# Low-rank products of the feed-forward part issued as array tiles: B of four fc blocks in row groups of 32, the proj middle in column groups of 32

## The edit

The product of the fc middle is written four times over, to partitions 0, 32, 64 and 96 (A is laid out 128 columns wide). B of the four fc blocks of a db lies in the four row groups of 32 of one 128-column block, and its four products are issued one behind the other into the four banks of the four fc blocks, each with a tile position in another row group, after the 8 weight products of all four blocks. One semaphore increment at the end of the four takes the place of one per block. The proj middle is split over four column groups of 32: product fb goes to group fb % 4, so the middle comes out as four partial sums on 128 partitions, and B of proj is laid out four times to add them. The bias of proj stands in three rows, now made on one partition and placed by DMA, and the rows of ones in the proj middle come from the bias operand of its evacuation.

```diff
@@ -80,11 +80,12 @@
     w_wk = din("w_wk", [C, C]); w_wv = din("w_wv", [C, C]); w_wr = din("w_wr", [C, C])
     w_wo = din("w_wo", [C, C])
     w_wfc = din("w_wfc", [FF, C]); w_wpj = din("w_wpj", [FF, C])
-    w_afc = din("w_afc", [128, CB * R]); w_apj = din("w_apj", [128, FB * R])
-    w_bfcB = din("w_bfcB", [R, FF]); w_bpjB = din("w_bpjB", [R, C])
+    w_afc = din("w_afc", [128, CB * 128]); w_apj = din("w_apj", [128, FB * 32])
+    w_bfcB = din("w_bfcB", [4 * R, C]); w_bpjB = din("w_bpjB", [R, C])
     w_bpj = din("w_bpj", [1, C])
     eye_f = din("eye_f", [128, 128]); eye_b = din("eye_b", [128, 128], BF16)
     ones1 = din("ones1", [1, 128])
+    ones3 = din("ones3", [128, 1])
 
     def scratch(name, shape):
         return nc.dram_tensor(name, shape, BF16, kind="Internal").ap()
...
@@ -99,13 +100,14 @@
         wpj = sb("wpj", [128, FB * 1024], BF16)
         xld = sb("xld", [128, 2048])
         xnn = sb("xnn", [128, 4096], BF16)
-        afc = sb("afc", [128, CB * R], BF16)
-        apj = sb("apj", [128, FB * R], BF16)
+        afc = sb("afc", [128, CB * 128], BF16)
+        apj = sb("apj", [128, FB * 32], BF16)
         mid = sb("mid", [128, 512], BF16)
         mid2 = sb("mid2", [128, 512], BF16)
         s_eyef = sb("s_eyef", [128, 128])
         s_eyeb = sb("s_eyeb", [128, 128], BF16)
         s_ones = sb("s_ones", [1, 128])
+        s_ones3 = sb("s_ones3", [128, 1])
         vec = sb("vec", [128, 72])
         ew = sb("ew", [128, 8])
         vw = sb("vw", [128, 8])
...
@@ -245,7 +247,7 @@
                     e.wait_ge(a_T, 4 * (i + 1))
                     for cb in range(CB):
                         o = cb * XW + 2
-                        t = e.matmul(p[0:16, :], afc[:, cb * 16:(cb + 1) * 16],
+                        t = e.matmul(p, afc[:, cb * 128:(cb + 1) * 128],
                                      xn_ct[:, o:o + 512], start=(cb == 0), stop=(cb == 7))
                     t.then_inc(pe_mid, 1)
 
...
@@ -267,20 +269,26 @@
                         e.wait_ge(v_sg, 8 * (i - 1) + 7 + db)
                     product(bank_v(db), slab(slab_v(i, db)), xv, 512, 0, pe_w)
 
-                def expand(i, fb):
-                    p = open_a(use_fc(i, fb))
-                    w = slab(slab_fc(i, fb))
-                    for cb in range(CB):
-                        o = cb * XW + 2
-                        t = e.matmul(p, w[:, cb * 128:(cb + 1) * 128],
-                                     xn_ct[:, o:o + 512], start=(cb == 0), stop=False)
-                    t.then_inc(pe_w, 1)
-                    if fb == 0:
+                def expand(i, db):
+
+                    for fb in range(4 * db, 4 * db + 4):
+                        p = open_a(use_fc(i, fb))
+                        w = slab(slab_fc(i, fb))
+                        for cb in range(CB):
+                            o = cb * XW + 2
+                            t = e.matmul(p, w[:, cb * 128:(cb + 1) * 128],
+                                         xn_ct[:, o:o + 512], start=(cb == 0), stop=False)
+                        t.then_inc(pe_w, 1)
+                    if db == 0:
                         e.wait_ge(a_A, use_mid(i) + 1)
                         if i == 0:
-                            e.wait_ge(q_B, 32)
-                    e.matmul(p, bfc[:, fb * 128:(fb + 1) * 128], mid[:, :],
-                             start=False, stop=True).then_inc(pe_fc, 1)
+                            e.wait_ge(q_B, 16 * 8)
+                    for j in range(4):
+                        t = e.matmul(bank_a(use_fc(i, 4 * db + j)),
+                                     bfc[32 * j:32 * j + 32, db * 128:(db + 1) * 128],
+                                     mid[32 * j:32 * j + 32, :], start=False, stop=True,
+                                     tile_position=(32 * j, 0))
+                    t.then_inc(pe_fc, 1)
 
                 def project(i, g):
                     tb, half = g // 2, g % 2
...
@@ -297,17 +305,20 @@
                     if g == 0:
                         e.wait_ge(a_A, use_mid2(i) + 1)
                         if i == 0:
-                            e.wait_ge(g_bias, 7)
+                            e.wait_ge(q_hml, 16 * 3)
                     e.matmul(bank_a(use_pj(i, g)), mid2[:, tb * 128:(tb + 1) * 128],
                              bpj[:, half * 512:(half + 1) * 512],
                              start=False, stop=True).then_inc(pe_pj, 1)
 
                 def middle2(i):
                     p = open_a(use_mid2(i))
+
                     for fb in range(FB):
-                        t = e.matmul(p[0:16, :], apj[:, fb * 16:(fb + 1) * 16],
+                        j = fb % 4
+                        t = e.matmul(p[32 * j:32 * j + 32, :], apj[:, fb * 32:(fb + 1) * 32],
                                      h[:, fb * 512:(fb + 1) * 512],
-                                     start=(fb == 0), stop=(fb == FB - 1))
+                                     start=(fb < 4), stop=(fb >= FB - 4),
+                                     tile_position=(0, 32 * j))
                     t.then_inc(pe_mid2, 1)
 
                 def output(i, g):
...
@@ -340,14 +351,12 @@
                 for tb in range(2, 4):
                     turn(0, tb)
                 e.wait_ge(q_a, 32)
-                e.wait_ge(g_ms, 5)
                 for i in range(NCH):
                     middle(i)
                     receive(i)
                     for db in range(8):
                         key_value(i, db)
-                        for fb in range(4 * db, 4 * db + 4):
-                            expand(i, fb)
+                        expand(i, db)
                     ahead = i + 1 < NCH
                     project(i, 0)
                     if ahead:
...
@@ -661,14 +670,13 @@
                 e.wait_ge(v_qd, ALL_STAGED)
                 for tb in range(4):
                     turned(0, tb)
-                e.wait_ge(g_ms, 5)
                 for i in range(NCH):
                     ahead = i + 1 < NCH
                     e.wait_ge(pe_mid, i + 1)
                     if i > 0:
-                        e.wait_ge(pe_fc, FB * i)
-                    e.activation(out=mid[0:16, :], in_=bank_a(use_mid(i))[0:16, :],
-                                 func=AF.Copy, scale=scl[0:16, 2:3]).then_inc(a_A, 1)
+                        e.wait_ge(pe_fc, 8 * i)
+                    e.activation(out=mid[:, :], in_=bank_a(use_mid(i)),
+                                 func=AF.Copy, scale=scl[:, 2:3]).then_inc(a_A, 1)
                     for db in range(8):
                         e.wait_ge(pe_w, slab_r(i, db) + 1)
                         if i > 0 and db == 0:
...
@@ -683,10 +691,10 @@
                             deviation(i + 1, db // 4)
                         terms(i, db)
                         for fb in range(4 * db, 4 * db + 4):
-                            e.wait_ge(pe_fc, FB * i + fb + 1)
+                            e.wait_ge(pe_fc, 8 * i + db + 1)
                             if i == 0 and fb == 0:
 
-                                e.wait_ge(g_bias, 7)
+                                e.wait_ge(q_hml, 16 * 3)
                             if i > 0 and fb == 0:
                                 e.wait_ge(pe_pj, 8 * i)
                             e.activation(out=h[:, fb * 512:(fb + 1) * 512],
...
@@ -697,8 +705,8 @@
                     if ahead:
                         turned(i + 1, 0)
                     e.wait_ge(pe_mid2, i + 1)
-                    e.activation(out=mid2[0:16, :], in_=bank_a(use_mid2(i))[0:16, :],
-                                 func=AF.Copy, scale=scl[0:16, 5:6]).then_inc(a_A, 1)
+                    e.activation(out=mid2[:, :], in_=bank_a(use_mid2(i)), func=AF.Identity,
+                                 scale=scl[:, 5:6], bias=s_ones3[:, 0:1]).then_inc(a_A, 1)
                     if ahead:
                         turned(i + 1, 1)
                     gate(i, 0)
...
@@ -714,12 +722,6 @@
             def _(e):
                 e.dma_start(out=afc[:, :], in_=w_afc[:, :]).then_inc(q_a, 16)
                 e.dma_start(out=apj[:, :], in_=w_apj[:, :]).then_inc(q_a, 16)
-                e.memset(mid[:, :], 0.0).then_inc(g_ms, 1)
-                e.wait_ge(g_ms, 1)
-                e.memset(mid2[:, :], 0.0).then_inc(g_ms, 1)
-                for j, row in enumerate((32, 64, 96)):
-                    e.wait_ge(g_ms, 2 + j)
-                    e.memset(mid2[row:row + 1, :], 1.0).then_inc(g_ms, 1)
 
                 for src, dst, done in ((w_wr, wr_s, q_cr), (w_wk, wk_s, q_ck),
                                        (w_wv, wv_s, q_cv)):
...
@@ -727,37 +729,32 @@
                         e.dma_start(out=dst[b * 128:(b + 1) * 128, :],
                                     in_=src[b * 128:(b + 1) * 128, :]).then_inc(done, 16)
                 e.wait_ge(v_qd, ALL_STAGED)
-                e.wait_ge(g_ms, 5)
                 e.memset(bfc[:, :], 0.0).then_inc(g_pad, 1)
                 e.wait_ge(g_pad, 1)
                 e.memset(bpj[:, :], 0.0).then_inc(g_pad, 1)
```

(83 more changed lines are left out.)

## What the kernel has to compute

```python
xn = layernorm(x)                              # x: (16, 4096, 1024)
# recurrent part
xk, xv, xr = mixes of xn and xn shifted by one time step
k, v, r = xk @ Wk.T, xv @ Wv.T, xr @ Wr.T
s = (sigmoid(r) * wkv(time_decay, time_first, k, v)) @ Wo.T   # wkv: scan over time
# feed-forward part, R = 16, Wq = 8-bit fake quantisation of W, per tensor
def qat_lora_linear(x, W, b, A, B):
    return x @ Wq.T + b + 2 * ((x @ A.T) @ B.T)
h = gelu(qat_lora_linear(xn, W_fc, b_fc, A_fc, B_fc))         # 4096 wide
f = qat_lora_linear(h, W_proj, b_proj, A_proj, B_proj)        # 1024 wide
y = x + s * silu(f)
```

## The kernel as it stood

| | us |
|---|---|
| median of 3 runs | 3311.37 (3309.19 to 3711.0) |
| the profiled execution, its own time | 3305.66 |
| its span, slowest core | 3304.1 (cores 3297.0 to 3304.1) |
| TensorE busy with matmuls | 2975.4 (90%), 14086 instructions |
| VectorE busy | 1966.0 (60%) |
| ScalarE busy | 1503.8 (46%) |
| mean granted TensorE clock, by core | 0.996 to 1.000 |

### Profiler output for the unedited kernel

How to read it: one execution, slowest core, us unless ns; L and a number is a source line. 1 busy time by engine, 2 the same in 40 slices (tenths; PEclk the granted TensorE clock), 3 DMA queues, 4 the chain that set the end, 5 groups by cost and what they waited for, 6 DMA issues and landing times.

```text
span 3304.1 us, 43009 instructions; the slowest of 8 cores (3297.0 to 3304.1 us)
## 1 busy us (share of the span) xinstructions
PE 2975.4 (90%) x14086; PEld 1347.2 (41%) x14086; DVE 1966.0 (60%) x2783; ACT 1503.8 (46%) x1906; POOL 40.0 (1%) x55
## 2 busy tenths in 40 slices
PE   0000999999999999999999999999999999999999
PEld 0000444444444444444444444444444444444444
DVE  0456765657484765657484765657484765657481
ACT  0034645536272635536271635536271735536271
POOL 1002000000000000000000000000000000000000
PEclk9999999999999999999999999999999999999999
DMA  9494424334251424334251524334251524334241
GB/s 151 157 278 103 144 89 132 109 99 144 77 167 57 151 89 133 107 102 141 80 166 55 153 89 132 108 101 140 83 166 52 157 86 134 106 102 125 85 120 42
DMA packets 190705, 389.19 MB, mean 118 GB/s; under 512 B 20852, under 2 KB 21109, under 8 KB 190088
## 3 DMA queue, kind: packets, MB, share of 16 engines
q1 hardware_dynamic: 188216, 377.71, 36.7%
q0 software_dynamic: 2272, 8.72, 2.1%
HBM read 353.12 MB, written 48.23 MB: 121 GB/s over the span
## 4 chain that ended last, share of the span: by engine, by line
PE 90%; SPq 4%; DVE 2%; ACT 2%; DMA 1%; issue 0%; DVEq 0%; ACTq 0%
PE PA L275 27%; PE PA L292 27%; PE PA L239 7%; PE PV L325 7%; PE PV L239 7%; PE PK L239 7%; PE PA L308 3%; PE PA L282 3%; SPq L796 3%; ACT stg L658 2%; DVE pm L531 1%; SPq L813 1%; PE PK L231 1%; PE PA L301 1%; PE PA L248 1%; DMA xld<-xd 1%
## 5 line engine op out<-in xcount | busy, mean ns | idle before, releaser
L275 PE MATMUL PA<-xn_ct,ring 128*128 128x512 bf16 x4096 | 972.0, 379 | 0.0
L292 PE MATMUL PA<-wpj,h 128*128 128x512 bf16 x4096 | 904.9, 379 | 0.0
L275 PEld LDWEIGHTS PA<-xn_ct,ring 128*128 128x128 bf16 x4096 | 399.0, 97 | 489.4
L292 PEld LDWEIGHTS PA<-wpj,h 128*128 128x128 bf16 x4096 | 399.4, 98 | 476.4 <-issue 0.4
L511 DVE TENSOR_TENSOR gt<-gt,PV 128x512 f32<-128x512 f32 x128 | 88.0, 687 | 678.1 <-PE PV L325 373.8
L692 ACT ACTIVATE h<-PA,vec,scl 128x512 bf16<-128x512 f32 x512 | 378.0, 776 | 163.1 <-PE PA L282 160.1
L646 ACT ACTIVATE gt<-PA,scl 128x512 f32<-128x512 f32 x128 | 86.2, 686 | 753.9 <-PE PA L301 753.7
L456 DVE TENSOR_TENSOR_SCAN ext<-vw,ext,PK 128x512 f32<-128x512 f32 x128 | 163.9, 1281 | 225.5 <-PE PK L239 211.7
L239 PE MATMUL PA<-xr,ring 128*128 128x512 bf16 x1024 | 225.5, 381 | 25.3 <-DVE xr L428 25.3
L239 PE MATMUL PV<-xv,ring 128*128 128x512 bf16 x1024 | 241.9, 379 | 0.0
L239 PE MATMUL PK<-xk,ring 128*128 128x512 bf16 x1024 | 241.8, 379 | 0.0
(11 more groups left out here) (91 smaller groups left out, 2646.6 us busy)
## 6 DMA issues: line engine op xcount, KB each, us to landing
ring<-wfc_s SPq DMA_DIRECT2D x512, 256.0 KB, 2.6
xld<-xd SPq DMA_DIRECT2D x64, 512.0 KB, 5.7
ring<-wr_s SPq DMA_DIRECT2D x128, 256.0 KB, 2.9
xres<-xd SPq DMA_DIRECT2D x128, 256.0 KB, 2.6
ring<-wk_s SPq DMA_DIRECT2D x128, 256.0 KB, 2.5
ring<-wv_s SPq DMA_DIRECT2D x128, 256.0 KB, 2.5
y<-xres SPq DMA_DIRECT2D x128, 256.0 KB, 2.0
stg<-w_wfc SPq DMA_DIRECT2D x8, 2048.0 KB, 53.9
```

Source lines behind the costliest of these rows:

```text
L275: t = e.matmul(p, w[:, cb * 128:(cb + 1) * 128], xn_ct[:, o:o + 512], start=(cb == 0), stop=False)
L292: e.matmul(p, h[:, fb * 512 + tb * 128:fb * 512 + (tb + 1) * 128], wpj[:, o:o + 512], start=(fb == 0), stop=False)
```

## Timing with the edit

Run time went down by 1.6%.

The changed kernel takes 3257.1 us against 3305.7 us in the profiled executions. The ratio of the undisturbed runs is 0.984 (95% interval 0.982 to 0.987): about 52 us faster, 1.6% (49 us in the two profiled executions). Times far above these (3519 to 3787 us) belong to executions in which one die ran at a lower clock throughout; they are left out of every comparison here.

A forecast was written before the change was run, and what follows sets the result against it. The prediction took TensorE, never idle after the first 12% of the span, as the bound. From 3311 us it took 129 us saved and added 40 us of waits, giving 3222, leaned to 3230 us; 8 in 10 between 3185 and 3315.

The forecast's parts named there:

- The products saved: Fc blocks and proj middle on TensorE: tiles running at once save 54 us and 75 us, together 129 us.
- the way to a loss that the prediction named: Tiled products on TensorE: no overlap, 0.16 us twice per block, about 3395 us; slower by over 2% had 0.08.
- The price of changing the tiling: Tiled blocks on TensorE: an exposed tail of 0.16 us at one or both ends, so 0.45 us per fc block.
- The new wait at the first proj group: First proj product, needing the bank of fc block 29: 2.5 us per chunk, 40 us given back in all.
- the bunched release: Four fc banks released together, gelus behind the block: some 1.8 us of new wait per chunk at the first proj product.
- VectorE's lag: Expand stage: gelus behind the block delay the inverse VectorE waits for, eating part of the slack; 0.7 us added per chunk.
- the sum of 3222 us: Whole kernel: 3311 us less 129 us saved plus 40 us given back.
- The lean to 3230: Whole kernel: forecast moved from 3222 to 3230 us, leaning a little towards a larger cost of the tile changes.

## Afterwards

### Why the prediction held, and which of its steps missed

The forecast was 3230 us with 3185 to 3315 us as its range, and faster by over 2% as the likeliest outcome at 0.56. The kernel took 3257 us and the ratio was 0.984, inside the range and on the side of faster, but short of 2%. The sum behind it lacked one term, the clock, and had the new wait too small; the width of the range took up both.

- **The products saved: right.** 129 us were forecast (0.45 us for a block of four fc tiles, 2.2 us for the 32 products of the proj middle). Measured are 54 us for the fc blocks (a db takes 10.83 instead of 11.25 us) and 83 us for the proj middle (7.00 to 1.84 us per chunk), together 137. Tiles in row groups and in column groups both run at once here, so the way to a loss that the prediction named, tiles that do not overlap and 3395 us, did not come up.
- **The price of changing the tiling: right.** 0.16 us was put down for a change, at one or both ends of a block. In a run where single 32-row products stood between full ones, each cost 0.42 us against 0.217 us for a full product. The Trainium skill says in "TensorEngine Tiling (Array Packing)", under "Tiling Modes", that changing the mode drains the engine. The trace agrees: a single tiled product costs 0.2 us more than a full one, and a block of four costs 0.41 to 0.45 us (10.83 us less 48 x 0.217, or 4 x 0.217 less the 0.42 saved), as much as that single one.
- **The new wait at the first proj group: the place right, the size low.** 2.5 us per chunk and 40 us in all were forecast, 3.3 us and 53 us were measured. The bank of fc block 29 was named rightly, but the bunched release was put at 1.8 us, two gelus. With VectorE's lag removed the wait was still 3.0 us, since the table load of gelu, 1.28 us, begins only when the awaited block is done. The prediction had no term for it. Before, with a release per block, ScalarE loaded the table (1547.7 to 1549.0 us) while TensorE was still at the second and third of the four fc blocks. With a one-column gelu that loads it ahead, the wait fell to 1.7 us: 1.8 was the price without the table.
- **VectorE's lag: right that it exists, wrong as an addend.** 0.7 us per chunk was added for it. In the changed kernel the exponentials of the last db end 0.8 us after the last block (1534.6 against 1533.8 us); before, they ended some 5 us ahead of it (1547.7 against 1552.6 us). The gelus wait for the later of the two and for the table, so the two causes do not add up. With VectorE's statistics and normalisation moved behind the last db, the waits fell only from 53.0 to 47.7 us, 0.3 us per chunk; with the last four blocks released one by one the lag alone still made 31.1 us, 1.9 per chunk. The prediction named the inverse, delayed by the gelus in front of it, as a source of the lag: VectorE waited for it 38 times in the changed kernel (73.6 us) and 16 times before (46.5 us), but how much of the lag comes from it is not shown.
- **The clock: missing from the sum.** In all 16 chunks of the changed kernel the granted clock fell to 0.50 (1.2 of 2.4 GHz) in or just behind the wait of 3.0 to 3.7 us, for some 2.6 to 6 us of the products behind it, which took 31.5 us more in all (936.4 against 904.9 us busy). No term of the prediction stood for this. With it, the 15 us of longer waits and the 8 us of larger savings the sum of 3222 us would have been 3222 + 31.5 + 15 - 8 = 3261 us, and 3257 were measured.
- **The lean to 3230: luck.** The 8 us on top of the sum stood for dearer changes of tiling. These came out no dearer than forecast, so that the lean moved the number towards the result for a reason that did not hold.

The main cause of the outcome, then: the tiles save 137 us of TensorE, and 87 us of it are given back at one place, the first proj group of each chunk, which after the last fc block waits for bunched gelus (53 us, and 2 us in the expand stage) and then starts at half clock (31.5 us). The shortest proof is in three kernels. With only the proj middle tiled, the time was 3221 us (ratio 0.975), without waits. With only the fc blocks tiled, it was 3333 us (1.007), with all of the waits. With both, but the last four blocks released one by one and VectorE's statistics moved behind the last db, it was 3186 us (0.962), without waits and with no dip.

On the table load, the Trainium skill has 1283 ns for it in "ScalarE: Activation LUTs", under "What ACT_TABLE_LOAD costs", and a drain of about 1380 ns besides. The load is 1283 ns in this trace too; the drain is not seen, as the exponentials end 0.02 us before a load and the gelus begin 0.01 us after it, and hiding the load gave back 1.27 us of wait. Here the measurement decides.

### What to carry to other kernels

Sharing one release among several products saves increments and changes of tiling, but the consumer's whole burst, with whatever it must load first, then stands behind the release: look for the next instruction that needs a buffer of that burst, and release singly there (this took 27 us off, and 71 with VectorE's statistics and normalisation moved too). Where two engines are late for the same wait, taking one away may show almost nothing (13.5 us); judge them together. Price a wait of TensorE with the clock behind it (31.5 us beside 53 here, though not behind every wait in other kernels of this case), and load a table ahead with a tiny activation where the engine idles before the awaited input.

### What the runs showed of the hardware

- Four 32-row products into four banks took 0.41 to 0.45 us together with the changes of tiling, a single one between full products 0.42 us; 32 products in four column groups took 1.84 us against 7.00 us, a factor of 3.8.
- The granted clock after TensorE's wait at the first proj group: it fell in all 16 chunks of the changed kernel (waits of 3.0 to 3.7 us) and in all 16 with the statistics late (3.0 us), and in none of 16 with the gelu table loaded ahead as well (1.7 us). The length of the wait does not decide it alone. With only the fc blocks tiled, 4 of 16 waits of 3.0 to 3.7 us had no dip behind them; with the last four blocks released one by one, 6 of 15 waits of 1.8 to 2.5 us had one, among them two of 1.81 us, and one of 2.48 us had none. What else decides it is open. The windows of the run with the late statistics, wait of 3.0 us first:

```profile
1525.90:1528.90 3.00, 0.02 (x4) 0.03 (x1) 2.81 (x4) 2.87 (x4) 0.00 (x0) 1.00 0.00 0
1528.90:1531.40 2.50, 2.49 (x8) 0.98 (x9) 0.86 (x2) 2.48 (x3) 0.00 (x0) 0.65 0.01 3
1531.40:1533.90 2.50, 2.50 (x9) 0.95 (x8) 0.79 (x2) 1.26 (x3) 0.00 (x0) 0.67 0.00 0
```

- The table load that stands in front of a waiting gelu did not start while the gelu waited: ScalarE idled 2.25 us and began the load of 1.28 us only when the block was done.
